# Turning token rows by two full 128-column transposes, and one block for the high channels

## The chip, the cores and the metric

The kernel runs on 1 core of one Trainium2 chip. The metric is the device time of one execution in microseconds, the median of three runs. TensorE (PE) multiplies and transposes, VectorE (DVE), ScalarE (ACT) and GpSimd (POOL) work elementwise, SyncE (SP) issues most DMAs.

## What is computed

The input is 64 sequences of 125 rows with 192 channels. Each goes through a token mixer, two attention layers, a quantised feed-forward layer and a routed one. Cut to its steps:

```python
h = depthwise_conv7(x) + b_dw                    # 192 channels, along the sequence
h = maxpool2(relu(w_pw @ h + b_pw))              # 125 rows become 62
y = layernorm(real(fft2(h)))                     # over rows and channels
y = y + relative_attention(y)                    # 8 heads of 64, values of 96, relative positions
y = y + ternary_feed_forward(layernorm(y))       # 192 to 2 x 512 to 192, quantised
y = y + rotary_attention(layernorm(y))           # 12 heads of 16, 3 key heads
y = y + p * expert(layernorm(y))                 # 1 of 8 experts for each row, 192 to 2 x 512 to 192
```

## The kernel before

**Tiles.** A tile is two sequences: 2 x 62 rows, held as rows 0-61 and 64-125 of 128 partitions. There are 32 tiles. Each passes through stages named `t_` (token mixer), `a_` (first attention), `f_` (feed-forward), `b_` (second attention) and `r_` (routing: choose an expert and scatter the row to DRAM). When all are scattered, a second loop, the experts' steps (`e_`), reads 128 rows of one expert at a time, 34 steps in this execution, and scatters the results to `out`.

**Order.** `overlapped` (L360) gives each engine one list of stages, written out by hand, each with how many turns late it runs. One turn of the loop does one stage of each kind, for different tiles: the attention `a_` of one tile beside the `b_` and `r_` stages of earlier ones. Engines take their list in order and wait on semaphores. TensorE's list begins with `a_project` (3 turns late), `b_transpose`, `a_output`, `b_project`, `a_relative`, and ends with `b_output`, `a_transpose_heads`, `a_transpose`, `f_down`. ScalarE has `f_tanh_gate`, `t_relu`, `r_copy_x`, `b_expo`, `f_square_y`, `t_copy_z`, `a_expo` in a row. VectorE's list begins with `f_residual`, and ends with `t_moments`, `r_choose_one`, `b_normalise`, `t_norm`, `a_normalise`, `r_slots`, `b_residual`.

**The way of the relative scores.** `a_relative` makes them, two copies of ScalarE (`a_copy_rel_odd`, `a_copy_rel_even`, with `f_normalise_in` between them) put them into SBUF, SyncE (`a_skew`, L431 and L436) writes them to DRAM and reads them back shifted with two DMAs into `rel_skew`, and `a_add_relative` adds them to the scores. Right behind these two DMAs, SyncE's `t_load_x` issues the load of a later tile of `x` (L383).

**Rows with channels on partitions.** A product over 192 channels needs them on partitions, 128 and 64. `xpose_rows` (L616) turns channels 0-127 to columns 0-127 of a PSUM bank, and channels 128-191 to rows 0-63 of columns 128-255. `copy_rows` (L962) takes them to SBUF with two copies, one of 128 rows and one of 64. Six stages go this way: `a_`, `b_`, `f_`, `r_` and `e_`, and the heads in `b_transpose_o`. Two of them, `a_copy_x` and `e_copy_x`, copy the 64 high rows twice, to rows 0-63 and 64-127, because their two sets of weights keep the last 64 rows on different halves of the partitions, so that two products over 64 rows lie on different rows of the array.

**The token mixer.** `t_transpose` (L654) turns the two sequences of a tile: two transposes of channels 0-127 and two of 128-191, the latter on rows 0-63. `t_copy_x` (L991) and `t_middle_tap` (L1002) take the high channels of each sequence by a copy of its own, since both go to one tile of 128 rows, `xT_hi`, `conv_hi`. After the convolution, `t_relu` (L1015) fills `hT`, whose third column block holds the high channels of both sequences on different rows; `t_dft` (L677) multiplies the low channels with full width, then each sequence's high channels with half the columns.

**Other lines that the prediction's steps name.** `normalise` (L1093; the operation is L1104) makes `a_in`, `f_in`, `b_in` and the routed row from a residual, with the scale and shift that GpSimd forms. `f_residual` (DVE, L1413) is the first of VectorE's list and makes `res_b`; its moments feed `b_in`. `f_square_y` (ACT, L1140) feeds GpSimd's `f_inv_sqrt_y`, and that VectorE's `f_quantise_y` (L1371 to L1373). `t_moments` takes `stats_t` of the second DFT's result. In a step of the experts VectorE copies the weights (`e_set_low_weights`), then gates (`e_silu`, L1574), which frees the bank of the next products.

## Time and profile before

| | us |
|---|---|
| median of 3 runs | 1147.58 |
| lowest and highest | 1145.1, 1148.45 |
| span of the profiled execution | 1143.6 |
| PE busy (share of the span) | 1027.4 (90%) |
| DVE busy | 823.1 (72%) |
| ACT busy | 767.0 (67%) |
| POOL busy | 392.9 (34%) |

The span goes from the first to the last instruction of one profiled execution; its own device time is not listed beside it, and the three runs lie 1.5 to 4.9 us above it. TensorE's granted clock is at its higher level (2.4 GHz) in nearly all of the span. A busy share is a sum over stages with different limits; which wait ends last in a stage is read from the chain of waits.

### The profile page before, as it was taken

To read this page: it belongs to the slowest core of one execution; us is meant where nothing else is said; L and a number is where in the kernel's file an instruction comes from. 1 tells how busy PE (TensorE), PEld (TensorE's weight loads), DVE (VectorE), ACT (ScalarE), POOL (GpSimd) and SP (SyncE) were. 2 spreads that over 40 slices of the span, in tenths; PEclk is the share of its full clock that TensorE was granted. 3 is DMA by queue.
4 is the path that set the end of the run, shared out by engine and by line. 5 is a ranking of instruction groups with operands and counts; after the bars stand their busy time and mean duration, and the time that the engine had idled before them with its cause. 6 is when DMAs were issued, how large, how long until landed. Compare 5 with 4: busy or idle time off the path is not lost.

```text
span 1143.6 us, 31757 instructions
## 1 busy us (share of the span) xinstructions
PE 1027.4 (90%) x9690; PEld 782.2 (68%) x9723; DVE 823.1 (72%) x2769; ACT 767.0 (67%) x2257; POOL 392.9 (34%) x1193
## 2 busy tenths in 40 slices
PE   3769989999999999999999999999999888999995
PEld 2546666766676666666766666767666677888884
DVE  2547878888888887888888888888887554555553
ACT  2447878877788878887888888878787532333331
POOL 2013333444344433333434434443344211222222
PEclk9989999999999999999999999999999999999999
DMA  6361111111111111111111111111111550122221
GB/s 228 115 174 35 35 42 40 47 40 40 40 40 40 51 47 40 49 46 41 40 40 40 40 40 40 47 40 40 40 42 41 138 175 29 54 61 59 59 58 38
DMA packets 75316, 67.29 MB, mean 59 GB/s; under 512 B 39373, under 2 KB 64752, under 8 KB 75152
## 3 DMA queue, kind: packets, MB, share of 16 engines
q1 hardware_dynamic: 65856, 51.16, 15.4%
q0 software_dynamic: 3680, 9.38, 2.3%
q10 hardware_dynamic: 5744, 6.29, 2.0%
q8 instruction: 20, 0.33, 0.1%
q14 instruction: 16, 0.13, 0.0%
HBM read 36.57 MB, written 30.53 MB: 59 GB/s over the span
## 4 chain that ended last, share of the span: by engine, by line
PE 41%; issue 21%; DMA 11%; DVE 11%; ACT 8%; POOL 3%; SPq 3%; POOLq 1%; DVEq 0%; ACTq 0%
PE bank_a L611 23%; DMA rel_skew<-rel_scores 6%; PE bank_b L611 5%; DMA rel_scores<-rel_tok 5%; PE bank_t L611 5%; PE bank_a L614 4%; PE bank_b L614 3%; ACT a_xT L960 2%; DVE o L1346 2%; PE bank_f L611 1%; DVE res_a L1316 1%; SPq L436 1%; ACT rel_tok L960 1%; ACT f_sq L1140 1%; ACT p L1167 1%
## 5 line engine op out<-in xcount | busy, mean ns | idle before, releaser
L1270 DVE SCALAR_TENSOR_TENSOR conv_lo<-xT_lo,c_taps,conv_lo 128x248 f32<-128x248 f32 x192 | 90.3, 470 | 29.0 <-ACT conv_hi L1011 29.0
L611 PE MATMUL bank_a<-a_xT,c_wq 64*128 64x128 f32 (+1 forms) x512 | 75.2, 289 | 17.8 <-ACT a_xT L960 17.8
L1215 ACT ACTIVATE e_tanh<-bank_a 128x512 f32<-128x512 f32 x34 | 20.3, 597 | 99.8 <-PE bank_a L611 99.8
L611 PEld LDWEIGHTS bank_a<-a_xT,c_wq 64*128 64x128 f32 (+1 forms) x512 | 63.0, 192 | 29.2 <-issue 19.6
L526 POOL TENSOR_TENSOR var_y<-ssq_y,c_eps 128x1 f32<-128x1 f32 x32 | 10.6, 331 | 198.8 <-ACT f_sq L1140 198.8
L611 PE MATMUL bank_a<-e_xT,w_now 128*128 128x128 f32 x544 | 68.8, 280 | 6.9 <-DVE e_gate L1574 1.4
L611 PE MATMUL bank_a<-c_wv,a_xT 64*64 64x384 f32 (+1 forms) x512 | 74.1, 503 | 0.7 <-ACT rel_tok L960 0.7
L611 PEld LDWEIGHTS bank_a<-e_xT,w_now 128*128 128x128 f32 x544 | 63.3, 191 | 15.9 <-issue 13.2
L611 PE MATMUL bank_a<-a_xT,c_wk 64*128 64x128 f32 (+1 forms) x512 | 70.0, 283 | 0.0
L611 PE MATMUL bank_a<-c_wo,oT 128*128 128x192 f32 x384 | 67.8, 326 | 0.0
L1274 DVE SCALAR_TENSOR_TENSOR conv_hi<-xT_hi,c_taps,conv_hi 128x124 f32<-128x124 f32 x192 | 65.4, 341 | 0.0
L611 PEld LDWEIGHTS bank_a<-a_xT,c_wk 64*128 64x128 f32 (+1 forms) x512 | 63.3, 193 | 0.0
L1569 DVE COPY w_now<-w_sb 128x512 f32 x34 | 14.5, 427 | 65.8 <-PE bank_a L611 64.6
L611 PEld LDWEIGHTS bank_a<-c_wo,oT 128*128 128x128 f32 x384 | 61.6, 190 | 0.1
L960 ACT ACTIVATE vBD<-bank_b 64x48 f32<-64x48 f32 x128 | 26.4, 206 | 48.6 <-PE bank_b L611 47.5
L1072 ACT ACTIVATE p<-bank_a,max 128x62 f32<-128x62 f32 x256 | 55.2, 336 | 0.2 <-DVE max L1334 0.2
L611 PE MATMUL bank_a<-rel_skew,ident 128*128 128x496 f32 x64 | 36.0, 643 | 19.4 <-DMA rel_skew<-rel_scores 19.1
L611 PE MATMUL bank_b<-w_sb,e_y 128*128 x272 | 50.0, 327 | 2.0 <-DVE e_row L1589 2.0
L1454 DVE TENSOR_REDUCE max<-bank_b 128x8 f32<-128x496 f32 x32 | 21.6, 674 | 37.5 <-PE bank_b L611 37.5
L601 POOL TENSOR_TENSOR pool_spare<-half 128x1 f32<-128x1 f32 x34 | 6.2, 183 | 121.3 <-DVE e_row L1589 121.3
L611 PEld LDWEIGHTS bank_a<-c_wv,a_xT 64*64 64x64 f32 (+1 forms) x512 | 22.2, 133 | 37.5 <-issue 36.5
L611 PEld LDWEIGHTS bank_b<-w_sb,e_y 128*128 128x128 f32 x272 | 43.4, 190 | 2.4 <-issue 2.3
(270 smaller groups left out, 3130.0 us busy)
## 6 DMA issues: line engine op xcount, KB each, us to landing
rel_scores<-rel_tok SPq DMA_DIRECT2D x32, 492.0 KB, 2.6
rel_skew<-rel_scores SPq DMA_DIRECT2D x64, 124.0 KB, 3.1
x_tok<-in_x SPq DMA_DIRECT2D x32, 187.5 KB
routed<-pad_rows SPq DMA_DIRECT2D x8, 579.0 KB, 5.9
e_rest<-routed SPq DMA_DIRECT2D x34, 97.0 KB, 2.0
e_tok<-routed SPq DMA_DIRECT2D x34, 96.0 KB, 2.0
w_sb<-in_w ACTq DMA_DIRECT2D x2, 1152.0 KB, 11.9
w_sb<-in_w ACTq DMA_DIRECT2D x2, 1024.0 KB, 6.6
```

The lines of the kernel that those rows point to most:

```text
L436: sp.dma_start(rel_skew[TP * b:TP * b + TP, :, :, :].rearrange("p a h s -> p (a h) s"), bass.AP(rel_dram.tensor, b * TP * 2 * RW + T - 1, ...
L611: return nc.tensor.matmul(dst, lhsT, rhs, start=start, stop=stop)
L614: return nc.tensor.transpose(dst, src, ident[0:src.shape[0], 0:src.shape[0]] if idn is None else idn)
L960: return nc.scalar.activation(dst, src, ACT.Copy)
L1072: last = nc.scalar.activation(p0[:, h, 0:T], pa1[:, h * T:(h + 1) * T], ACT.Exp, bias=max0[:, h:h + 1])
L1140: nc.scalar.activation(f_sq[:, :], f_y[:, :], ACT.Square, accum_out=ssq["y"][:, :]).then_inc(var_ready["y"], 1)
L1215: nc.scalar.activation(e_tanh[:, :], pa0[:, :], ACT.Tanh, scale=0.5).then_inc(e_tanhr, 1)
L1270: c.mark(v.scalar_tensor_tensor(conv_lo[:, :, :], xT_lo[:, :, k:k + PAIRS], c_taps[:, 0, k:k + 1], conv_lo[:, :, :], ALU.mult, ALU.add))
L1274: ins = v.scalar_tensor_tensor(conv_hi[:, :], xT_hi[:, k:k + PAIRS], c_taps[:, 1, k:k + 1], conv_hi[:, :], ALU.mult, ALU.add)
L1346: last = v.tensor_tensor(o0[:, :, :].rearrange("p (h a) d -> p h a d", a=2)[:, :, h2, :], heads[h2][:, :, 0:DV], inv0[:, h2, :].unsqueeze( ...
L1454: c.mark(v.tensor_reduce(max1[:, 0:2 * REP], outer, axis=AX.X, op=ALU.max, negate=True))
L1569: v.tensor_copy(w1_now[:, :], weights_of(e, 0)).then_inc(e_lo_set, 1)
```

## The change

Row by row:

- `xpose_rows` and `f_transpose_x` turn channels 0-127 and channels 64-191, both with 128 columns, so all 128 rows of columns 128-255 hold data. `copy_rows` is one copy of 128 x 256, used by all, `a_copy_x` and `e_copy_x` among them.
- Weights with two blocks of rows keep the last 64 rows on rows 64-127 (zeros on rows 0-63), or hold rows 0-127 and 64-191 (`_rows_over`): there, one set of products takes the first block in full and the last 64 rows of the second, the other the second in full and the first 64 rows of the first. The loads of the experts' `w2` follow.
- `x_tok` is loaded by two DMAs: channels 0-127 of both sequences, and channels 128-191 of both side by side. Three transposes instead of four; the high channels of both sequences come out on 128 rows, and `xT_hi` and `conv_hi` are filled by one operation each.
- `hT` gets a fourth block: `t_relu` writes the high channels of each sequence to its own columns (two operations instead of one), and `t_dft` is two products of full width.
- In `b_scores` the third group moves to rows 64-127 and the other bank; VectorE's maximum and shift follow. The rotation's two half products become one.
- The memsets of six tiles at the start go.

```diff
@@ load_x
-                sp.dma_start(x_tok[:, :, :], src.rearrange("b s c -> s b c")).then_inc(x_loaded, 16)
+                for at, part in ((slice(0, 2 * P), slice(0, P)), (slice(2 * P, 2 * D), slice(P, D))):
+                    sp.dma_start(x_tok[:, at].rearrange("s (b c) -> s b c", b=2),
+                                 src[:, :, part].rearrange("b s c -> s b c")).then_inc(x_loaded, 16)
@@ gpsimd
-            for t_ in (kBD, p0, f_xqT, vBD, qT1, kBD_hi, p1, oT1, b_xT, r_xT):
+            for t_ in (kBD, p0, vBD, p1):
@@ xpose_rows
-                xpose(dst[0:KB, P:2 * P], src[:, P:D]).then_inc(sig, 1)
+                xpose(dst[:, P:2 * P], src[:, KB:D]).then_inc(sig, 1)
@@ t_transpose
-                    xpose(pt[:, b * SEQ:(b + 1) * SEQ], x_tok[:, b, 0:P])
-                for b in range(2):
-                    last = xpose(pt[0:KB, (2 + b) * SEQ:(3 + b) * SEQ], x_tok[:, b, P:D])
-                last.then_inc(t_xpose, 1)
+                    xpose(pt[:, b * SEQ:(b + 1) * SEQ], x_tok[:, b * P:(b + 1) * P])
+                xpose(pt[:, 2 * SEQ:3 * SEQ], x_tok[:, 2 * P:2 * D]).then_inc(t_xpose, 1)
@@ t_dft
-                for b in range(2):
-                    mm(pt[b * TP:(b + 1) * TP, 0:D], hT[:, 2, :], c_dft[:, 1 + b, :], start=False).then_inc(t_z, 1)
+                mm(pt[:, 0:D], hT[:, 2:4, :].rearrange("p b s -> p (b s)"), c_dft[:, 1, :], start=False).then_inc(t_z, 1)
@@ a_project
-                        mm(dst[:, hp * P:(hp + 1) * P], w[:, 0, hp * P:(hp + 1) * P], a_xT[:, 0, :], start=hp == 0, stop=False)
+                        mm(dst[:, hp * P:(hp + 1) * P], w[:, kt, hp * P:(hp + 1) * P], a_xT[:, kt, :], start=hp == 0, stop=False)
...
-                    for w, dst, r in ((c_wq0, pa0, slice(0, KB)), (c_wk0, pa2, slice(KB, P))):
+                    for w, dst, kt, r in ((c_wq0, pa0, 1, slice(KB, P)), (c_wk0, pa2, 0, slice(0, KB))):
@@ b_scores
-                groups = ((pb0, 0, 0, kBD_lo, slice(0, KB)), (pb1, 0, 0, kBD_lo, slice(KB, P)), (pb0, REP * T, 1, kBD_hi, slice(0, KB)))
+                groups = ((pb0, 0, 0, kBD_lo, slice(0, KB)), (pb1, 0, 0, kBD_lo, slice(KB, P)), (pb1, REP * T, 1, kBD_hi, slice(KB, P)))
@@ copy_rows
-                copy(dst[:, 0, :], src[:, 0:P])
-                copy(dst[0:KB, 1, :], src[0:KB, P:2 * P]).then_inc(sig, 1)
+                copy(dst[:, :, :].rearrange("p a b -> p (a b)"), src[:, 0:2 * P]).then_inc(sig, 1)
@@ t_copy_x
-                for b in range(2):
-                    last = copy(xT_hi[b * KB:(b + 1) * KB, HALO:HALO + SEQ], pt[0:KB, (2 + b) * SEQ:(3 + b) * SEQ])
-                last.then_inc(t_xT, 1)
+                copy(xT_hi[:, HALO:HALO + SEQ], pt[:, 2 * SEQ:3 * SEQ]).then_inc(t_xT, 1)
@@ t_relu
-                nc.scalar.activation(hT[:, 2, 0:T], pooled[:, 2, :], ACT.Relu, bias=c_bpw[:, 1:2]).then_inc(t_h, 1)
+                for b in range(2):
+                    r = slice(b * KB, (b + 1) * KB)
+                    last = nc.scalar.activation(hT[r, 2 + b, 0:T], pooled[r, 2, :], ACT.Relu, bias=c_bpw[r, 1:2])
+                last.then_inc(t_h, 1)
@@ a_copy_x
-                copy(a_xT[:, 0, :], pa0[:, 0:P])
-                copy(a_xT[0:KB, 1, :], pa0[0:KB, P:2 * P])
-                copy(a_xT[KB:P, 1, :], pa0[0:KB, P:2 * P]).then_inc(a_xTr, 1)
+                copy_rows(a_xT, pa0, a_xTr)
@@ b_rotate
-                c.mark(v.tensor_tensor(rot_s[:, :, 0:hd], qk[:, :, hd:HD],
-                                       c_rope[:, 1:2, 0:hd].broadcast_to([P, n, hd]), ALU.mult))
-                c.link(v.tensor_tensor(rot_s[:, :, hd:HD], qk[:, :, 0:hd],
-                                       c_rope[:, 1:2, hd:HD].broadcast_to([P, n, hd]), ALU.mult))
+                halves = qk.rearrange("p h (a d) -> p h a d", a=2)
+                c.link(v.tensor_tensor(rot_s[:, :, :].rearrange("p h (a d) -> p h a d", a=2), halves[:, :, ::-1, :],
+                                       c_rope[:, 1:2, :].broadcast_to([P, n, HD]).rearrange("p h (a d) -> p h a d", a=2), ALU.mult))
@@ weights
-    out[:, 0], out[:KB, 1] = w[:P], w[P:]
+    out[:, 0], out[KB:, 1] = w[:P], w[P:]
...
+    return np.stack([w[:P], w[KB:]], 1)
```

`t_middle_tap` changes as `t_copy_x`, `b_copy_q` as `copy_rows` (with its scale), `a_project_v` and `e_gate_up` as `a_project`.

## Rows read from the trace of the kernel before

**Rows 1.** Chain of waits, a late turn: start us, us, what.

```profile
514.07 1.10 PE bank_a L611 x2
...
541.40 1.10 PE bank_a L611 x2
...
544.55 0.88 PE bank_t L611 x8
...
545.45 0.05 DVE stats_t L1255
```

**Rows 2.** Chain of waits, a turn in time.

```profile
189.11 0.38 PE bank_a L614 x2
...
189.52 0.43 ACT r_xT L960 x2
...
192.79 0.20 POOL quant_step_y L514
...
193.12 0.23 DVE quant_unit_y L1371
```

**Rows 3.** Waits of the span: us in total, times, longest us.

```profile
PE bank_a L611 <- DMA rel_skew<-rel_scores: 19.1, 19, 5.7
PE bank_a L611 <- ACT a_xT L960: 17.8, 32, 0.8
...
DVE quant_unit_y L1371 <- POOL quant_step_y L514: 6.3, 16, 0.7
```

**Rows 4.** Timeline, the same turn in time: start us, us, instruction.

```profile
189.11 0.33 ACT L1018 ACTIVATE hT<-pooled,c_bpw 128x62 f32<-128x62 f32 x1
...
199.59 0.71 ACT L960 ACTIVATE a_xT<-bank_a 128x128 f32<-128x128 f32 x3
...
202.99 0.55 ACT L1104 ACTIVATE b_in<-res_b,norm_shift_f,rstd_f 128x192 f32<-128x192 f32 x1 [0.69 <-POOL norm_shift_f L543]
...
203.29 0.27 PE L611 MATMUL bank_a<-a_xT,c_wq 64*128 64x128 f32 x1
...
203.67 0.43 PE L614 MATMUL bank_b<-ident,b_in 128*128 128x128 f32 x2
```

**Rows 5.** Groups of ScalarE by form: busy us, mean ns, idle before.

```profile
L960 ACT ACTIVATE oT<-bank_a 128x256 f32<-128x256 f32 x32 | 12.3, 383 | 3.7 <-PE bank_a L614 1.7
```

**Rows 6.** Timeline, the late turn: the first DFT, and VectorE ahead of `stats_t`.

```profile
542.34 0.32 PE L611 MATMUL bank_t<-c_dft,hT 128*128 128x192 f32 x1
542.50 0.32 PE L611 MATMUL bank_t<-c_dft,hT 128*128 128x192 f32 x1
...
543.23 0.28 PE L611 MATMUL bank_a<-c_rw,r_xT 128*128 128x8 f32 x1
...
545.20 0.16 DVE L1373 TENSOR_TENSOR qscale_y<-inv_unit_y,rstd_y 128x1 f32<-128x1 f32 x1
```

**Rows 7.** Groups of TensorE by form: both transposes of `k_rep`.

```profile
L614 PE MATMUL bank_b<-ident,k_rep 128*128 128x128 f32 x32 | 8.7, 273 | 0.0
...
L614 PE MATMUL bank_b<-ident,k_rep 128*64 128x128 f32 x32 | 8.7, 273 | 0.0
```

**Rows 8.** The tile `rel_skew` at 536 to 542 us, then at 861 to 867.

```profile
DMA to landing us min/median/max: 3.0/3.4/3.9
...
DMA to landing us min/median/max: 3.0/3.1/3.1
```

**Rows 9.** Timeline, a step of the experts.

```profile
1046.13 0.68 DVE L1574 SCALAR_TENSOR_TENSOR e_gate<-e_tanh,bank_a 128x512 f32<-128x512 f32 x1
...
1046.93 1.86 PEld L611 LDWEIGHTS bank_a<-e_xT,w_now 128*128 128x128 f32 x16 [0.38 <-issue]
```

**Rows 10.** Chain of waits, the start.

```profile
21.94 0.43 SPq L419
22.42 4.33 DMA x_tok<-in_x
...
58.85 0.46 ACT conv_hi L1011
```

More of the change, by code:

```diff
@@ L351, in load_weights @@
         def load_weights(queue, es, landed):
-            for part, src, r in ((0, w1, slice(0, KB)), (1, w2, slice(KB, P))):
-                queue.dma_start(w_sb[:, es, part, :], src[es, 0:P, :].rearrange("e p n -> p e n")).then_inc(landed, 16)
-                queue.dma_start(w_sb[r, es, 2, :], src[es, P:D, :].rearrange("e p n -> p e n")).then_inc(landed, 16)
+            for part, src, rows, r, rest in ((0, w1, slice(0, P), slice(KB, P), slice(P, D)),
+                                             (1, w2, slice(KB, D), slice(0, KB), slice(0, KB))):
+                queue.dma_start(w_sb[:, es, part, :], src[es, rows, :].rearrange("e p n -> p e n")).then_inc(landed, 16)
+                queue.dma_start(w_sb[r, es, 2, :], src[es, rest, :].rearrange("e p n -> p e n")).then_inc(landed, 16)
         block = ctx.enter_context(nc.Block())
@@ L930, in e_gate_up @@
                 pe.wait_ge(e_lo_set, 2 * j + 2)
-                sides = ((w1_now, pa0, slice(0, KB), e_gated, e_g), (w2_now, pa1, slice(KB, P), e_yr, e_u))
+                sides = ((w1_now, pa0, 0, slice(KB, P), e_gated, e_g), (w2_now, pa1, 1, slice(0, KB), e_yr, e_u))
                 blocks = [slice(c * P, (c + 1) * P) for c in range(HID1 // P)]
-                for w, dst, r, freed, sig in sides:
+                for w, dst, kt, r, freed, sig in sides:
                     after_previous(pe, freed, j)
                     for c in blocks:
-                        mm(dst[:, c], w[:, c], e_xT[:, 0, :], start=c is blocks[0], stop=False)
+                        mm(dst[:, c], w[:, c], e_xT[:, kt, :], start=c is blocks[0], stop=False)
                 pe.wait_ge(e_hi_set, j + 1)
                 for c in blocks:
-                    for w, dst, r, freed, sig in sides:
-                        last = mm(dst[:, c], w12_hi_now[r, c], e_xT[r, 1, :], start=False, stop=c is blocks[-1])
+                    for w, dst, kt, r, freed, sig in sides:
+                        last = mm(dst[:, c], w12_hi_now[r, c], e_xT[r, 1 - kt, :], start=False, stop=c is blocks[-1])
                         if c is blocks[-1]:
@@ L1008, in t_middle_tap @@
                                      ACT.Identity, scale=tap[:, 0, :], bias=bias[:, 0, :])
-                for b in range(2):
-                    r = slice(b * KB, (b + 1) * KB)
-                    last = nc.scalar.activation(conv_hi[r, :], pt[0:KB, (2 + b) * SEQ:(2 + b) * SEQ + PAIRS],
-                                                ACT.Identity, scale=tap[r, 1, :], bias=bias[r, 1, :])
-                last.then_inc(t_mtap, 1)
+                nc.scalar.activation(conv_hi[:, :], pt[:, 2 * SEQ:2 * SEQ + PAIRS],
+                                     ACT.Identity, scale=tap[:, 1, :], bias=bias[:, 1, :]).then_inc(t_mtap, 1)
             def t_relu(m):
@@ L1201, in e_copy_x @@
                 act.wait_ge(e_xpose, j + 1)
-                copy(e_xT[:, 0, :], pt[:, 0:P])
-                copy(e_xT[0:KB, 1, :], pt[0:KB, P:2 * P])
-                copy(e_xT[KB:P, 1, :], pt[0:KB, P:2 * P]).then_inc(e_xTr, 1)
+                copy_rows(e_xT, pt, e_xTr)
             def e_set_high_weights(j):
```

64 lines of the change are left out of this document (29 added, 35 removed).

## The prediction

> **What bounds the kernel now.** I read the totals first (the table above), where TensorE is busy most of the time; that is a share, not a limit. So I went on to turns of the tile loop in the chain of waits, then to the timeline of the links that the change touches. The loop has 32 tiles, and a turn takes about 27 us: TensorE adds the shifted scores at 514.07 and again at 541.40 [rows 1]. The chain shows two kinds of turn.
>
> In a **late turn** [rows 1] the shifted scores come back from DRAM after TensorE has run out of other work. They arrive, TensorE adds them at 541.40, runs on to the end of the second DFT at 545.43, VectorE starts `stats_t` at 545.45, and from there VectorE works through its list in order. In a **turn in time** [rows 2] DMA has no part. ScalarE copies the routed row (`r_xT`), takes the exponential and squares `f_y`; GpSimd forms the step, and VectorE waits for it (`quant_unit_y`). The waits [rows 3] count the two: 19 turns in which TensorE waits for the scores, and 16 in which VectorE waits for the step; some have both. Of the 29 settled turns I count 17 as late and 12 as in time.
>
> Both kinds go on alike [rows 4]: VectorE's list ends in the next turn's `res_b`; GpSimd and ScalarE make `b_in` of it, and TensorE's `b_transpose` needs that. The reader should compare two ends: `b_in` is done at 202.99 + 0.55 = 203.54, the last of the attention's projections start at 203.29, and `b_transpose` starts at 203.67. Two paths arrive together, one through `b_in`, one through `a_xT` and the projections. From there TensorE runs its order without a gap that matters, to the next scores.
>
> **The change part by part.** The time is summed against the span of the profiled execution, 1143.6 us. The median of the runs is 1147.58, so 4.0 us lie around it by the median (1.5 to 4.9 by the lowest and highest run); I add the same 4.0 to the result.
>
> *The copy of `a_xT`.* Three copies, 0.71 us in a row [rows 4], become one of 128x256. `oT` has that shape and takes 0.383 us [rows 5]. So the projections can start 0.71 - 0.38 = 0.33 us earlier. But they end at `b_transpose`, which waits for `b_in`, and nothing on the way to `b_in` changes: `res_b` comes from VectorE's own list. What is late next is `b_in`. The gain there lies within the 0.13 us from its end to the start of `b_transpose`. A wait by itself can take as little as 0.02 (545.43 to 545.45, the end of the DFT to `stats_t` [rows 1]), which leaves 0.11, or all of the 0.13, which leaves nothing. I take 0.07 us a turn, about the middle; over 29 turns **-2.0 us** (0 to -3.2). If `b_in` were not a bound, it would be 0.33 us a turn; that is a rival.
>
> *The DFT over channels.* Two full and four half-wide passes become four full ones. The full passes start at 542.34 and 542.50, 0.16 apart, and the router's product at 543.23 [rows 6]: 0.89 us now, 4 x 0.16 = 0.64 afterwards, 0.25 less. Only late turns have it on the path, and there VectorE's preceding operation, `qscale_y`, ends at 545.20 + 0.16 = 545.36 [rows 6], 0.09 before `stats_t`. `stats_t` needs nothing of it, so the two can overlap: the gain is at least 0.09 and at most 0.25. I take the middle, 0.17. 17 late turns x 0.17 = **-2.9 us** (bounds -1.5 and -4.2).
>
> *The ReLU.* Two operations become three, since the high channels of the two sequences go to different columns. It stands right ahead of `r_xT` on ScalarE. The second now starts at 189.11 and lasts 0.33 [rows 4], and `r_xT` starts at 189.52, when TensorE's transpose has ended [rows 2]. A third ReLU ends at 189.44 + 0.33 = 189.77 if nothing overlaps, and makes `r_xT` 0.25 late; 0 is the other bound. I take 0.17, nearer the upper end, since ScalarE has no gap there but operations in a row overlap somewhat. The merged copy of `r_xT` gives back 0.43 - 0.38 = 0.05. In turns in time this is on the path: +0.12 us x 12 = **+1.4 us** (bounds -0.05 and +0.20 a turn, so -0.6 and +2.4). In late turns the step is covered: `quant_unit_y` waits there for VectorE's own list.
>
> *The other copies.* `f_xqT`, `b_xT`, `oT1`, `qT1` go from two copies to one (0.05 us each), `xT_hi` and `conv_hi` from two to one. Their readers on TensorE come later in its order than the copies end; VectorE's convolution starts a little sooner, but its list is then held by the projections. The cover is TensorE's order; without it they would be worth 0.05 us each (0.43 - 0.38, as for `r_xT`), the last two as much as one copy's 0.4. I cost them at nothing in the loop.
>
> *Transposes.* The second of each pair turns 128 columns instead of 64. Of `k_rep` both widths take the same mean, 273 ns [rows 7]: I take 0. The upper bound is a second half twice as long: of a pair's 0.38 us [rows 2] some 0.19 more, on the path for `r_transpose` in 12 turns and for `b_transpose` in 29, 41 x 0.19 = +7.8; no row is near it. `x_tok` needs three instead of four, covered by VectorE's list.
>
> *Scores, rotation, row halves.* In `b_scores` the third group moves to the other bank and rows; the same number of products, and VectorE reads the same two blocks, in the other order: 0. Rotation has one operation fewer, some 0.05 us, covered by TensorE's pointwise products: 0 in the loop.
>
> *The load of x.* One DMA of 187.5 KB in 768-byte rows becomes two, of 512 and 256 bytes a row, twice the pieces. SyncE issues it right after the two reads of the scores, so it can disturb them. The later of the two lands after 3.9 us in the turn that adds at 541.40, and after 3.1 near the loop's end, where no load follows [rows 8]. But TensorE waits for the scores in only 19 turns [rows 3], and the load follows in nearly all, so the load by itself does not decide it. I take 0 for the split; bounds: all reads as good as the best, some 0.5 us in 17 turns (-8.5), or all worse than the worst (rival). By the Trainium skill ("DMA: Bandwidth & Descriptors", Specifications) transfers want at least 512 bytes a piece, and below that the engine reads, modifies and writes; by it the 256-byte part runs below line rate, which lengthens the load and speaks against this edit. No run here shows that part yet, and the load has most of a turn until its transpose; by this rule alone the sum would stay as it is, unless the reads suffer.
>
> *Experts.* ScalarE's `e_xT` loses two copies a step, but a step is held elsewhere [rows 9]: TensorE's next weights load at 1046.93, when VectorE's `e_gate` (1046.13 + 0.68 = 1046.81) has freed the bank. The transpose that gets wider lies in TensorE's slack. 0 for 34 steps, except 0.3 us at the first.
>
> *Start and end.* Before the loop settles, SyncE issues one more DMA ahead of the weights, and a second for the next tile: `x_tok` was issued at 22.42 and took 4.33 us [rows 10]. One issue costs 0.43 (L419, same rows). The second piece costs nothing if bytes decide, and at most the load's 4.33 over again; I take +0.1, near the lower end, since the bytes are the same. Less 0.19 for the missing transpose (half of the pair in rows 2) and 0.33 for `a_xT`: 0. In the next two turns the chain runs through `a_xT` and both copies of `conv_hi`, 0.46 us for the second [rows 10], so 0.33 + 0.4 each: **-1.4 us** (0 to -1.6). In the last tiles small copies and the rotation are exposed: **-0.7**, bounds 0 and -1.5. Removed memsets and one third less of the DFT's table are covered by the load of the weights.
>
> Sum: -2.0 - 2.9 + 1.4 - 1.4 - 0.7 - 0.3 = **-5.9 us**, 1137.7 for the span, 1141.7 with the 4.0 around it: **1142 us**, 0.5% faster. About 0.3% (3.4 us) is what a measurement of this kernel can tell from no change.
>
> **The rivals.**
> - *The projections' head start reaches the loop.* For it: TensorE waits for `a_xT` in every one of 32 turns, 17.8 us in all [rows 3]. Against it: the two ends of `b_in` and of the projections [rows 4]. It decides if `b_in` comes more than 0.2 us sooner. It gives another 0.33 - 0.07 = 0.26 us x 29 = -7.5: 1134 us. Chance 0.12.
> - *It cancels.* If the scores are in time in nearly all turns, the DFT gives nothing and the ReLU costs 0.12 x 29 = +3.5; with -2.0 and -2.4 from the ends that is -0.9: 1146.7 us. For it: the turns in time are nearly as frequent as the late ones [rows 3], and every earlier copy gives DMA more room. Chance 0.25.
> - *Slower: the reads of the scores land late in every turn.* Place: the second read, with 500 pieces of the load behind it instead of 250. Price: say it lands at 4.1 us, 1.0 above the best where the worst is now 0.8 above it. A turn in time becomes 0.9 late (TensorE is ready 0.1 after the best), of which 0.12 + 0.16 is covered: +0.6 x 12 = +7.2. A late one, now between 3.4 and 3.9, lands some 0.5 later: +0.5 x 17 = +8.5. With -2.9, -2.0 and -2.4 that is +8.4: 1156 us. It decides once the second read takes 3.9 us in every turn. For it: the read with no load of x behind it, near the loop's end, landed after 3.1 [rows 8]. Against it: 13 turns of 32 without a wait for the scores, most with the load [rows 3]. The rule above on small pieces is what would lengthen it. Chance 0.17.
> - That the change isn't what it says can't be: widths and counts are fixed in the program.
>
> **How the numbers follow.** Forecast 0.46, rivals 0.12, 0.25, 0.17. Of the forecast's 0.46 some 0.06 falls within 0.3%, since its terms' bounds reach above -3.4. Faster 0.46 - 0.06 + 0.12 = 0.52; same 0.25 + 0.06 = 0.31; slower 0.17. The range, 1133 to 1153, leaves out most of the last rival and the lower edge of the first, and holds the unknown terms of the others.
>
> **What would show it.** Right: `a_xT` one copy of 0.38 us, and TensorE now waiting for `b_in` at `b_transpose` by 0.3 to 0.5 us a turn; the DFT at 0.64 us with `stats_t` right behind `qscale_y`; `r_xT` later after TensorE's transpose, by some 0.15; the experts' steps as before. Wrong: no wait for `b_in` (first rival); `quant_unit_y` waiting in far more than 16 turns (second); second reads of 3.9 us or more in most turns (third); or a step of the experts that moves at all.

## The result, and the profile after

The changed kernel takes 1152.43 us in the median (1148.81 to 1159.88, 16 runs) against 1147.46 for the kernel before in the same series: a ratio of 1.0044, 95% interval 1.0027 to 1.0062. It is slower by 0.44%, a little more than the 0.3% that a measurement here can tell from nothing. The forecast was 1142, faster. That 1152.4 still lies inside the forecast's range (1133 to 1153) is luck: what took it there is in none of the range's terms. The profiled execution has a span of 1150.0 us against 1143.6, at the same granted clock (0.990 against 0.989).

ScalarE did get shorter, which is what the merged copies were to do: 719.7 us against 767.0. The page after, part 1:

```profile
PE 1007.9 (88%) x9594; PEld 782.2 (68%) x9627; DVE 829.7 (72%) x2737; ACT 719.7 (63%) x1933; POOL 390.4 (34%) x1187
```

Where the time came from is seen first in the issues of the scores' write, one in each turn (the timeline of SyncE). Between the 7th and the 31st lie 24 settled turns. Before, then after:

```profile
209.75 0.34 SPq L431 DMA_DIRECT2D rel_scores<-rel_tok  x1
...
858.62 0.35 SPq L431 DMA_DIRECT2D rel_scores<-rel_tok  x1
```

```profile
209.40 0.35 SPq L434 DMA_DIRECT2D rel_scores<-rel_tok  x1
...
864.25 0.35 SPq L434 DMA_DIRECT2D rel_scores<-rel_tok  x1
```

The first of the two comes 0.35 us sooner, and then 24 turns take 654.85 instead of 648.87: +5.98 of the span's +6.4. The loss of this profiled execution is in the settled loop, a quarter of a microsecond in each turn.

The waits after (engine, tile and line, who ended the wait: us in all, times, longest) tell which wait grew:

```profile
ACT b_in L1099 <- POOL norm_shift_f L546: 68.8, 32, 3.4
...
PE bank_b L617 <- ACT b_in L1099: 25.4, 30, 1.9
PE bank_a L614 <- DMA rel_skew<-rel_scores: 21.1, 22, 6.5
...
DVE quant_unit_y L1364 <- POOL quant_step_y L517: 10.0, 25, 0.7
...
PE bank_a L614 <- ACT a_xT L960: 6.5, 27, 0.5
```

Against [rows 3], TensorE waits for `a_xT` 6.5 us instead of 17.8: the merged copy arrives early, as planned. In return it waits for `b_in` at `b_transpose` 25.4 us in 30 turns. Before, that wait was there once, and another one was there in every turn (waits before):

```profile
DVE conv_lo L1270 <- ACT conv_hi L1011: 29.0, 32, 8.9
...
ACT b_in L1104 <- POOL norm_shift_f L543: 24.2, 29, 3.4
...
PE bank_b L614 <- ACT b_in L1104: 1.7, 1, 1.7
```

VectorE used to wait for ScalarE's `conv_hi` ahead of its convolution, 0.26 us in the mean of the settled turns. After the change only 3 such waits are left (18.6 us, at the start). Until then, this wait had kept VectorE idle while GpSimd formed `var_f` and `neg_mean_f`, the first two of its four operations on the way to `b_in`. The timeline of a turn in time before, from `res_b` on; its `b_in` is the row at 202.99 of [rows 4]:

```profile
200.51 0.42 DVE L1413 SCALAR_TENSOR_TENSOR res_b<-bank_f,dequant_y,res_f 128x192 f32<-128x192 f32 x1 [0.48 <-issue]
...
201.36 0.18 DVE L1257 BATCH_NORM_AGGREGATE meanvar_f<-stats_f 128x2 f32<-128x6 f32 x1
...
201.63 0.18 POOL L537 TENSOR_TENSOR var_f<-meanvar_f,c_eps 128x1 f32<-128x1 f32 x1 [0.65 <-DVE meanvar_f L1257]
...
201.77 0.18 POOL L538 TENSOR_TENSOR neg_mean_f<-meanvar_f,c_eps 128x1 f32<-128x1 f32 x1
201.78 0.48 DVE L1270 SCALAR_TENSOR_TENSOR conv_lo<-xT_lo,c_taps,conv_lo 128x248 f32<-128x248 f32 x1 [0.24 <-ACT conv_hi L1011]
202.03 0.66 POOL L541 TENSOR_TENSOR rstd_f<-var_f,half 128x1 f32<-128x1 f32 x1
```

And a turn after:

```profile
554.86 0.42 DVE L1406 SCALAR_TENSOR_TENSOR res_b<-bank_f,dequant_y,res_f 128x192 f32<-128x192 f32 x1 [0.48 <-issue]
...
555.72 0.18 DVE L1250 BATCH_NORM_AGGREGATE meanvar_f<-stats_f 128x2 f32<-128x6 f32 x1
...
555.81 0.46 DVE L1263 SCALAR_TENSOR_TENSOR conv_lo<-xT_lo,c_taps,conv_lo 128x248 f32<-128x248 f32 x1
555.99 0.33 POOL L540 TENSOR_TENSOR var_f<-meanvar_f,c_eps 128x1 f32<-128x1 f32 x1 [0.63 <-DVE meanvar_f L1250]
556.18 0.34 DVE L1267 SCALAR_TENSOR_TENSOR conv_hi<-xT_hi,c_taps,conv_hi 128x124 f32<-128x124 f32 x1
556.27 0.30 POOL L541 TENSOR_TENSOR neg_mean_f<-meanvar_f,c_eps 128x1 f32<-128x1 f32 x1
...
556.44 0.47 DVE L1263 SCALAR_TENSOR_TENSOR conv_lo<-xT_lo,c_taps,conv_lo 128x248 f32<-128x248 f32 x1
...
556.65 0.69 POOL L544 TENSOR_TENSOR rstd_f<-var_f,half 128x1 f32<-128x1 f32 x1
...
557.64 0.55 ACT L1099 ACTIVATE b_in<-res_b,norm_shift_f,rstd_f 128x192 f32<-128x192 f32 x1 [2.20 <-POOL norm_shift_f L546]
...
558.32 0.44 PE L617 MATMUL bank_b<-ident,b_in 128*128 128x128 f32 x2 [0.89 <-ACT b_in L1099]
```

The reader should look at what VectorE does while GpSimd forms `var_f`. Before, it is idle until 201.78, and `var_f` and `neg_mean_f` take 0.18 us each. After, the convolution has begun at 555.81, and they take 0.33 and 0.30. Each ends 0.05 us behind the VectorE operation that it started in: `var_f` at 556.32, `conv_lo` at 556.27; `neg_mean_f` at 556.57, `conv_hi` at 556.52. From `res_b` to `b_in` it is 2.48 us before (202.99 - 200.51) and 2.78 after (557.64 - 554.86). The groups by line show that this holds over 32 turns, and that its mirror image does (count, busy us, mean ns, idle before). Before:

```profile
L541 POOL TENSOR_TENSOR rstd_f<-var_f,half 128x1 f32<-128x1 f32 x32 | 20.4, 637 | 2.5
...
L537 POOL TENSOR_TENSOR var_b<-meanvar_b,c_eps 128x1 f32<-128x1 f32 x32 | 11.5, 360 | 6.3 <-issue 6.2
...
L538 POOL TENSOR_TENSOR neg_mean_f<-meanvar_f,c_eps 128x1 f32<-128x1 f32 x32 | 5.8, 181 | 0.0
L537 POOL TENSOR_TENSOR var_f<-meanvar_f,c_eps 128x1 f32<-128x1 f32 x32 | 5.8, 180 | 24.2 <-DVE meanvar_f L1257 24.0
```

After:

```profile
L544 POOL TENSOR_TENSOR rstd_f<-var_f,half 128x1 f32<-128x1 f32 x32 | 21.7, 678 | 2.5
...
L540 POOL TENSOR_TENSOR var_f<-meanvar_f,c_eps 128x1 f32<-128x1 f32 x32 | 10.2, 319 | 23.2 <-DVE meanvar_f L1250 22.9
L541 POOL TENSOR_TENSOR neg_mean_f<-meanvar_f,c_eps 128x1 f32<-128x1 f32 x32 | 9.3, 291 | 0.0
...
L540 POOL TENSOR_TENSOR var_b<-meanvar_b,c_eps 128x1 f32<-128x1 f32 x32 | 6.4, 199 | 6.2 <-issue 6.2
```

`var_f` went from 180 to 319 ns and `neg_mean_f` from 181 to 291. `var_b`, the same operation a little later, had the convolution beside it before and took 360; now it lies beside `qr`, which reads PSUM, and takes 199. The routed row that needs `var_b` is made most of a turn later; `b_in`, which needs `var_f`, is what TensorE waits for.

The other signs: the reads of the scores, issue to landing (least, median, most), are as they were, 2.7/3.1/4.2 before, with the load of `x` in two pieces behind them:

```profile
DMA to landing us min/median/max: 2.8/3.1/4.8
```

And the ReLU, the routed row and the DFT over channels after:

```profile
542.53 0.39 ACT L1011 ACTIVATE hT<-pooled,c_bpw 128x124 f32<-128x124 f32 x1
542.82 0.69 ACT L1014 ACTIVATE hT<-pooled,c_bpw 64x62 f32<-64x62 f32 x2
...
543.53 0.38 ACT L960 ACTIVATE r_xT<-bank_a 128x256 f32<-128x256 f32 x1
...
544.66 0.81 PE L614 MATMUL bank_t<-c_dft,hT 128*128 128x192 f32 x4
...
545.31 0.51 PE L614 MATMUL bank_a<-c_rw,r_xT 128*128 128x8 f32 x4
```

### The profile page after: what moved, and what is told of

The parts are those of the page before. It is cut to its first block, busy times and chain, and to the rows that moved or that the text cites. A ratio compares the mean times of both kernels' runs of the same rounds, so it can differ in the third digit from the quotient of the medians.

```text
span 1150.0 us, 31268 instructions
## 1 busy us (share of the span) xinstructions
PE 1007.9 (88%) x9594; PEld 782.2 (68%) x9627; DVE 829.7 (72%) x2737; ACT 719.7 (63%) x1933; POOL 390.4 (34%) x1187
## 4 chain that ended last, share of the span: by engine, by line
PE 32%; issue 24%; DVE 16%; ACT 11%; POOL 8%; DMA 6%; SPq 2%; DVEq 1%; POOLq 1%; ACTq 0%
PE bank_a L614 16%; PE bank_b L614 6%; PE bank_t L614 4%; PE bank_b L617 3%; DMA rel_skew<-rel_scores 2%; DMA rel_scores<-rel_tok 2%; PE bank_f L614 2%; ACT p L1162 2%; POOL rstd_f L544 2%; DVE o L1339 2%; ACT f_tanh L1131 1%; ACT b_in L1099 1%; ACT f_sq L1135 1%; ACT hT L1014 1%; POOL rstd_y L515 1%
## 5 line engine op out<-in xcount | busy, mean ns | idle before, releaser
L1263 DVE SCALAR_TENSOR_TENSOR conv_lo<-xT_lo,c_taps,conv_lo 128x248 f32<-128x248 f32 x192 | 89.7, 467 | 18.6 <-ACT conv_hi L1006 18.6
L1099 ACT ACTIVATE b_in<-res_b,norm_shift_f,rstd_f 128x192 f32<-128x192 f32 x32 | 17.5, 547 | 68.8 <-POOL norm_shift_f L546 68.8
L614 PE MATMUL bank_a<-rel_skew,ident 128*128 128x496 f32 x64 | 36.9, 658 | 21.4 <-DMA rel_skew<-rel_scores 21.1
```

What stands on the lines that cost most here:

```text
L614: return nc.tensor.matmul(dst, lhsT, rhs, start=start, stop=stop)
L1099: nc.scalar.activation(dst, src, ACT.Identity, scale=rstd[k][:, :], bias=shift[k][:, :]).then_inc(done, 1)
L1263: c.mark(v.scalar_tensor_tensor(conv_lo[:, :, :], xT_lo[:, :, k:k + PAIRS], c_taps[:, 0, k:k + 1], conv_lo[:, :, :], ALU.mult, ALU.add))
```

## The experiments

To read them all alike, I cut a turn into three legs, each a mean over the 24 settled turns of one profiled execution: from the issue of the write to `res_b` (leg 1, with the scores' way and VectorE's list), from `res_b` to `b_in` (leg 2, with GpSimd's four operations), from `b_in` to the next issue (leg 3). "Repeats" is the turn that occurs most often to within 0.01 us, a turn in which nothing came late; where too few agree, the shortest group. The ratio is that to the kernel before, measured beside each.

| kernel | leg 1 | leg 2 | leg 3 | 24 turns | repeats | ratio, 95% interval |
|---|---|---|---|---|---|---|
| before | 17.78 | 2.49 | 6.77 | 648.87 | 26.65 | 1 |
| after | 17.74 | 2.79 | 6.76 | 654.85 | 27.12 | 1.0044 (1.0027 to 1.0062) |
| e1_conv_after_mean | 17.68 | 2.40 | 6.95 | 648.75 | 26.98 | 0.9983 (0.9969 to 0.9996) |
| e3_mean_on_vector | 17.63 | 2.40 | 6.76 | 642.82 | 26.74 | 0.9949 (0.9923 to 0.9974) |
| e4_tokens_alone | 17.62 | 2.79 | 6.76 | 652.14 | 26.97 | 1.0089 (1.0060 to 1.0118) |
| e5_tokens_undone | 17.84 | 2.78 | 6.76 | 656.95 | 27.12 | 1.0034 (1.0013 to 1.0054) |
| e6_old_relu_dft | 17.68 | 2.78 | 6.76 | 653.28 | 26.98 | 1.0103 (1.0065 to 1.0141) |
| e7_fin_after_scores | 18.12 | 2.39 | 6.33 | 644.12 | 26.75 | 0.9877 (0.9844 to 0.9911) |
| e8_before_mean_on_vector | 17.76 | 2.50 | 6.78 | 648.78 | 26.7 | 1.0012 (0.9988 to 1.0036) |
| e9_dft_alone | 17.96 | 2.49 | 6.77 | 653.34 | 26.98 | 1.0012 (0.9988 to 1.0035) |
| e10_mean_and_fin | 18.05 | 2.40 | 6.33 | 642.77 | 26.74 | 0.9866 (0.9844 to 0.9888) |
| e11_after_fin | 18.04 | 2.79 | 6.33 | 651.80 | 27.12 | 0.9971 (0.9957 to 0.9986) |
| e12_before_fin | 17.97 | 2.49 | 6.34 | 643.07 | 26.67 | 0.9926 (0.9901 to 0.9950) |
| e13_hold_old_relu_dft | 17.67 | 2.39 | 6.95 | 648.31 | 26.83 | 1.0009 (0.9988 to 1.0030) |
| e14_before_mean_and_fin | 17.92 | 2.50 | 6.35 | 642.51 | 26.66 | 0.9921 (0.9897 to 0.9945) |
| e15_mean_fin_old_relu | 18.01 | 2.40 | 6.33 | 641.66 | 26.59 | 0.9893 (0.9868 to 0.9918) |

The theory to begin with: the convolution, freed from its wait, runs beside GpSimd's operations and slows them, and `b_in`, which was already as late as the projections, comes later still. The main rival: the load of `x` in two pieces, or anything else in the new layout, holds the turn.

**e1: the convolution put back where it was.** One wait of VectorE on GpSimd's semaphore:

```diff
                     dve.wait_ge(t_mtap, m + 1)
+                    if not isinstance(m, int) or 0 <= m - 3 < TILES:
+                        dve.wait_ge(var_eps["f"], 3 * (m - 3) + 2)
```

> The changed kernel, with VectorE's convolution held until GpSimd has formed var_f and neg_mean_f, as it came out by itself in the kernel before. Theory (the convolution, started earlier by the shorter copies, runs beside GpSimd's operations and slows them): var_f and neg_mean_f fall from 0.32 and 0.29 back to 0.18 us each, b_in starts 0.25 us sooner in a turn, times 29 is 7.3 us: 1145 us, ratio to the kernel before 0.998. Rival 1 (the two loads of x, or anything else of the changed layout, holds the turn): no part of that moves, ratio 1.004 as for the changed kernel. Rival 2 (VectorE's own list is the bound): the added wait costs 0.4 us a turn, 1164 us, ratio 1.015.

Measured 0.9983, 1144.2 us in the median, 0.6% below the changed kernel. One turn of its timeline:

```profile
551.16 0.18 POOL L540 TENSOR_TENSOR var_f<-meanvar_f,c_eps 128x1 f32<-128x1 f32 x1 [0.63 <-DVE meanvar_f L1250]
551.30 0.18 POOL L541 TENSOR_TENSOR neg_mean_f<-meanvar_f,c_eps 128x1 f32<-128x1 f32 x1
551.51 0.50 DVE L1265 SCALAR_TENSOR_TENSOR conv_lo<-xT_lo,c_taps,conv_lo 128x248 f32<-128x248 f32 x1 [0.45 <-POOL neg_mean_f L541]
551.56 0.57 POOL L544 TENSOR_TENSOR rstd_f<-var_f,half 128x1 f32<-128x1 f32 x1
...
552.43 0.55 ACT L1099 ACTIVATE b_in<-res_b,norm_shift_f,rstd_f 128x192 f32<-128x192 f32 x1 [1.82 <-POOL norm_shift_f L546]
```

The two operations are back at 0.18, and leg 2 is shorter by 0.39. An added wait made the kernel faster, and the rival, of which nothing was touched, is out as the main cause. Leg 3 grew by 0.19, which I had not foreseen; e7 follows that up.

**e3: the two operations moved to VectorE**, behind its own aggregate, so that nothing can run beside them; they go from GpSimd's `scale_and_shift` for `f`:

```diff
                 moments(c, "f", res_b[:, :])
+                dve.wait_ge(var_ready["f"], m + 1)
+                v.tensor_scalar(var["f"][:, :], mv["f"][:, 1:2], EPS, None, ALU.add).then_inc(var_eps["f"], 1)
+                v.tensor_scalar(neg_mean["f"][:, :], mv["f"][:, 0:1], -1.0, None, ALU.mult).then_inc(var_eps["f"], 1)
```

> The changed kernel, with var_f and neg_mean_f formed by VectorE right behind its aggregate, two operations of about 0.16 us, and only the power and the product left on GpSimd. Theory (b_in sets the turn): GpSimd's 0.6 us before the power go, some 0.4 of VectorE come in, and the 0.27 us from the aggregate's end to GpSimd's start shrink; b_in starts about 0.5 us sooner than in the changed kernel, and TensorE can use at most the 0.83 us that it waits at b_transpose; 0.5 x 29 is 14.5: 1138 us, ratio to the kernel before 0.992. Rival (b_in only ends a wait that would end there anyway, by VectorE's list or by the loads): ratio 1.004, as for the changed kernel, or above it by VectorE's 0.3 us a turn, 1.012.

Measured 0.9949. Leg 2 falls by 0.39, somewhat less than 0.5, with leg 3 as in the changed kernel, and TensorE's wait for `b_in` falls from 25.4 us to this (waits of e3):

```profile
PE bank_b L618 <- ACT b_in L1100: 14.2, 26, 1.5
```

**e4: a part of the change that should hurt by itself.** The kernel before, with the hunks `load_x`, `t_transpose`, `t_copy_x` and `t_middle_tap`:

```diff
-                for b in range(2):
-                    r = slice(b * KB, (b + 1) * KB)
-                    last = nc.scalar.activation(conv_hi[r, :], pt[0:KB, (2 + b) * SEQ:(2 + b) * SEQ + PAIRS],
-                                                ACT.Identity, scale=tap[r, 1, :], bias=bias[r, 1, :])
-                last.then_inc(t_mtap, 1)
+                nc.scalar.activation(conv_hi[:, :], pt[:, 2 * SEQ:2 * SEQ + PAIRS],
+                                     ACT.Identity, scale=tap[:, 1, :], bias=bias[:, 1, :]).then_inc(t_mtap, 1)
```

> The kernel before, with the token mixer's input side of the change alone: two loads of x, three transposes, one copy of xT_hi, one conv_hi. Everything else is as before. Theory: ScalarE ends conv_hi some 0.6 us sooner, VectorE's convolution starts without a wait beside GpSimd, var_f and neg_mean_f take 0.3 us each, b_in comes 0.2 to 0.3 us later, and nothing is given back: 0.25 x 29 is 7 us, 1154 us, ratio 1.006. Rival (the two loads disturb the reads of the scores): also slower, but with reads that land after 3.9 us or more, and var_f at 0.18. Rival (neither): ratio 0.999 to 1.0.

Measured 1.0089, even more than expected. GpSimd's groups by line:

```profile
L539 POOL TENSOR_TENSOR var_f<-meanvar_f,c_eps 128x1 f32<-128x1 f32 x32 | 9.8, 307 | 24.5 <-DVE meanvar_f L1252 24.3
L540 POOL TENSOR_TENSOR neg_mean_f<-meanvar_f,c_eps 128x1 f32<-128x1 f32 x32 | 9.2, 288 | 0.0
```

Fewer and shorter operations on ScalarE, and leg 2 is 0.30 longer. Legs 1 and 3 are not, so in the settled turns the two loads of `x` do nothing to the scores' way. The settled turns account for 3.3 of the 7.1 us by which the profiled span is longer (1150.7 against 1143.6); what lies outside them is not explained.

**e5: the same part taken out of the changed kernel** (the hunks of e4 reversed, one load of `x`):

```diff
-                for at, part in ((slice(0, 2 * P), slice(0, P)), (slice(2 * P, 2 * D), slice(P, D))):
-                    sp.dma_start(x_tok[:, at].rearrange("s (b c) -> s b c", b=2),
-                                 src[:, :, part].rearrange("b s c -> s b c")).then_inc(x_loaded, 16)
+                sp.dma_start(x_tok[:, :, :], src.rearrange("b s c -> s b c")).then_inc(x_loaded, 16)
```

> The changed kernel, with the same input side undone: one load of x, four transposes, two copies of xT_hi, two of conv_hi. Theory: the merged a_xT still brings conv_hi forward by 0.33 us against the kernel before, which is more than the 0.27 us that VectorE waited, so the convolution still starts beside GpSimd, var_f and neg_mean_f stay near 0.3 us, and the time stays above the kernel before: 1150 to 1153 us, ratio 1.003 to 1.005. Rival (the two loads of x are the cause): ratio 0.995 to 1.0.

Measured 1.0034, as the theory said, and with one load of `x` the kernel stays slower than before:

```profile
L538 POOL TENSOR_TENSOR var_f<-meanvar_f,c_eps 128x1 f32<-128x1 f32 x32 | 9.5, 297 | 24.9 <-DVE meanvar_f L1255 24.8
```

Either half of the change alone takes the 0.26 us away that VectorE had to wait. The cost is paid once, whichever does it.

**e6: the ReLU and the DFT as before**, in the changed kernel:

```diff
-                for b in range(2):
-                    r = slice(b * KB, (b + 1) * KB)
-                    last = nc.scalar.activation(hT[r, 2 + b, 0:T], pooled[r, 2, :], ACT.Relu, bias=c_bpw[r, 1:2])
-                last.then_inc(t_h, 1)
+                nc.scalar.activation(hT[:, 2, 0:T], pooled[:, 2, :], ACT.Relu, bias=c_bpw[:, 1:2]).then_inc(t_h, 1)
...
-                mm(pt[:, 0:D], hT[:, 2:4, :].rearrange("p b s -> p (b s)"), c_dft[:, 1, :], start=False).then_inc(t_z, 1)
+                for b in range(2):
+                    mm(pt[b * TP:(b + 1) * TP, 0:D], hT[:, 2, :], c_dft[:, 1 + b, :], start=False).then_inc(t_z, 1)
```

> The changed kernel, with the DFT over channels and the ReLU as before: two ReLU operations, two full and four half-wide passes. In the changed kernel VectorE waits for quant_step_y in 25 turns of 32, 0.4 us each, so the third ReLU is on the path there and the shorter DFT is not: I expect quant_step_y 0.15 to 0.25 us sooner and the turn 0.1 to 0.2 us shorter, 1147 to 1149.5 us, ratio to the kernel before 1.000 to 1.003. Rival (the prediction's own terms for the two edits, 2.9 us gained and 1.4 lost): undoing them costs 1.5 us, 1153.9, ratio 1.006.

A miss: 1.0103, slower still. Yet the turn that repeats is 26.98, 0.14 shorter, as expected, and 24 turns are 1.6 us shorter than in the changed kernel. What is longer lies ahead of them: the first six turns took 176.98 us in the profiled execution against 169.48. Most of that is one turn, 32.87 us against 27.55, in which TensorE's granted clock fell; the end of the next section comes back to it.

**e7: what the hold of e1 cost.** e1, with `f_in` moved on ScalarE:

```diff
-                (2, a_copy_rel_odd), (3, f_normalise_in), (2, a_copy_rel_even), (2, a_bias_qw), (3, f_round_x),
+                (2, a_copy_rel_odd), (2, a_copy_rel_even), (3, f_normalise_in), (2, a_bias_qw), (3, f_round_x),
```

> The changed kernel with the convolution held until var_f and neg_mean_f are formed (as in e1_conv_after_mean), and on ScalarE f_in moved behind the second copy of rel_tok. In that run the issue of the scores' write came 1.70 us after the first copy of rel_tok, against 1.51 in the changed kernel, since f_in between the copies waited for VectorE's res_f by way of norm_shift_a. Theory (that is what the hold cost): the second copy no longer waits, 0.19 us and, as f_in is no longer between them, up to 0.5 us a turn come off the path: 0.19 x 29 is 5.5, 1139 us, ratio 0.994. Rival (f_x then comes late on VectorE and holds the key blocks): ratio 0.998 or above.

Measured 0.9877, below the 0.994 expected. Leg 3 falls from 6.95 to 6.33, and the repeating turn from 26.98 to 26.75. With `f_in` moved and no hold (e11), leg 3 is 6.33 as well, from 6.76: the move by itself gives 0.43, and the hold's 0.19 is gone. So the hold had put VectorE's `res_f` on the way of the scores, through `norm_shift_a` and `f_in` between the two copies.

**e8: e3's edit in the kernel before.**

> The kernel before, with var_f and neg_mean_f formed by VectorE (as in e3_mean_on_vector). b_in comes about 0.4 us sooner, but the projections still end where they did, and b_transpose started 0.13 us after b_in: the gain is at most 0.13 a turn, 0 to 3.8 us: 1142 to 1146 us, ratio 0.997 to 1.0. What separates it from e3_mean_on_vector is then what the change is worth where b_in holds neither of the two. Rival (b_in alone was the bound before, not two paths together): 0.4 x 29 is 11.6 us, 1135 us, ratio 0.990.

Measured 1.0012: no gain, but not for the reason that I gave. `b_in` did not come sooner at all (leg 2 is 2.50): the power starts 0.15 us earlier and now meets the start of the convolution, 0.82 us instead of 0.66 in the mean of the settled turns. So it says nothing of what lies behind `b_in`, and once more that GpSimd's time depends on what VectorE does beside it.

**e9: the ReLU and the DFT of the change, in the kernel before** (the hunks of e6 the other way round).

> The kernel before, with the DFT over channels and the ReLU of the change alone. The prediction's terms: 2.9 us gained in late turns, 1.4 lost in turns in time: 1144.7 us, ratio 0.9987. Rival (the third ReLU costs more, since the turns that it lengthens by quant_step_y are most): slower by 0.1 us in some 20 turns, 1148 us, ratio 1.002. var_f stays at 0.18 us in either case, since nothing ahead of the convolution is shortened.

Measured 1.0012, interval 0.9988 to 1.0035: not told from no change, and the prediction's 0.9987 lies outside by a hair. The settled turns speak against a gain: 653.34 us, +4.5, all of it in leg 1.

**e11 and e12: the move of `f_in` alone**, in the kernel after and in the kernel before.

> The changed kernel with f_in behind the second copy of rel_tok and nothing else. f_in did not wait between the copies there. Theory: the write comes 0.45 us sooner and late turns become turns in time, 27.11 us each instead of 27.24 in the median: 0.13 x 29 is 4 us, 1148 us, ratio 1.000 to 1.002; var_f and neg_mean_f stay at 0.3 us and b_in late. Rival (late scores are what holds the changed kernel): 0.45 x 29 is 13 us, ratio 0.993.

> The kernel before with the same move of f_in and nothing else. Its turns in time take 26.65 us and its median turn 27.02; without late scores they come near 26.7: 0.3 x 29 is 9 us, ratio 0.992, and against e11_after_fin the change is then worse by 0.4 us a turn, 1.0 per cent, more than the 0.44 measured. Rival (late turns have another cause): ratio 0.999.

Measured 0.9971 and 0.9926. e12 came as expected; e11 is faster than its 1.000 to 1.002, though its settled turns, 3 us shorter than in the changed kernel, are near the 4 expected. With the scores a little earlier most turns repeat (19 and 14 of 24 to within 0.02 us), and this gives the cleanest comparison of the change: 27.12 against 26.67, +0.45 us for a turn in which nothing is late. The difference in time is 0.45%, not the 1.0 that I expected; in 24 settled turns it is 651.80 against 643.07, 8.7 us or 0.8% of the span, so the rest has come back outside them (the first six turns took 166.41 us against 171.96).

**e13: e1 and e6 together.**

> The changed kernel with the convolution held until var_f and neg_mean_f are formed (as in e1_conv_after_mean) and the DFT over channels and the ReLU as before (as in e6_old_relu_dft). In e6_old_relu_dft the turns in time took 26.98 us against 27.11. Theory (the third ReLU costs 0.14 us in each turn in time, the long DFT only bears on late ones): turns of 26.85 against 26.99, a median of 24 settled turns, 0.14 x 29 is 4 us, ratio 0.995 if the first turns are as in e1_conv_after_mean, 0.998 if the long DFT makes as many turns late as it did before. Rival (the DFT's shorter passes matter more): ratio 1.000 or above.

The turn that repeats is 26.83 against 26.98, 0.15 less, as the theory said. The time, 1.0009, is above both numbers expected and is the rival's figure; its interval overlaps with that of e1.

**e10, e14 and e15: both fixes, in the change, in the kernel before, and in the change without its ReLU and DFT.** The fixes are e3's edit and e7's move of `f_in`, without the hold of e1.

> The changed kernel with var_f and neg_mean_f formed by VectorE (as in e3_mean_on_vector) and f_in behind the second copy of rel_tok (as in e7_fin_after_scores). The write of the scores is issued about 0.45 us sooner in a turn, which helps turns in which the scores come late, but e3_mean_on_vector had hardly any left: 17 of its settled turns took 26.74 us to the hundredth. Theory (a turn in time runs through quant_step_y, and ScalarE has the same work before it): as e3_mean_on_vector, ratio 0.993 to 0.996. Rival (the write sets the turn): 0.45 x 29 is 13 us less than there, ratio 0.984.

> The kernel before with the two edits of e10_mean_and_fin: var_f and neg_mean_f formed by VectorE, f_in behind the second copy of rel_tok. The difference to e10_mean_and_fin is the change alone, with GpSimd's delay and the late scores out of the way of both. Theory (the settled turns are then equal, 26.67 us here and 26.74 there, and the change is worth nothing in them): 24 settled turns of 641 to 643 us, ratio 0.990 to 0.993. Rival (the shorter a_xT brings its 0.33 us a turn once b_in no longer holds): the settled turns here are longer by 0.2 us or more, 26.9 and above, 647 us, ratio 0.996.

> e10_mean_and_fin with the ReLU and the DFT over channels as before. Theory (the third ReLU costs 0.14 us in each turn in time, as in e6_old_relu_dft and e13_hold_old_relu_dft): turns of 26.60 us against 26.74, 0.14 x 29 is 4 us, ratio 0.983 to 0.985 if the scores stay in time. Rival (the longer DFT matters, as the whole times of e6_old_relu_dft and e13_hold_old_relu_dft came out above the kernels that they are to be compared with): ratio 0.989 or above.

e10 measured 0.9866, faster than expected and nearer the rival's 0.984; its settled turns (642.77) are those of e3 (642.82), as the theory said, so what came on top lies outside them. e14 measured 0.9921, with settled turns of 642.51 as the theory said: with the same two fixes in both kernels, the change is worth nothing in the settled loop. In the whole time it is worth something: 0.9866 against 0.9921, intervals apart. Where these 0.5% lie the two profiles don't show: 5.25 of the 5.8 us between their spans lie ahead of the settled turns, but most of that is one turn of e14, its slowest execution, in which TensorE waited 2.00 us for the scores and its granted clock stood at 0.50 from 164 to 170 us (31.88 us against 26.70). The shorter `a_xT` does not bring its 0.33 us there, for TensorE still waits for `b_in` in e10 as it does in e3. e15 shows the third ReLU's price for the third time, 26.59 against 26.74, and again a time above that of the kernel with the new DFT (0.9893 against 0.9866, intervals overlap), which is its rival's figure.

e10 and e7 beat both kernels of this case, by more than 1% in the median. What does most of it is GpSimd's operations out of the convolution's way and the scores written sooner: e14 has both without the change and gives 0.9921. The rest of e10's gain comes with the change.

## Why the prediction was wrong, step by step

- **"VectorE's convolution starts a little sooner, but its list is then held by the projections ... I cost them at nothing in the loop."** This step failed. The start was as said (18.69 us after the issue of the write instead of 19.09, means of the settled turns), and the list was indeed held later, but I asked only who waits for the convolution, not what runs beside it. In the same words about `a_xT`, "nothing on the way to `b_in` changes", this is what was wrong: two GpSimd operations on that way became 0.14 and 0.11 us longer, the power 0.04. Leg 2 grew by 0.30 us, 7.2 us in 24 turns. e1, e3, e4 and e5 show it from four sides. The rows to price it stood in the trace of before: `var_b`, beside the convolution, 360 ns, and `var_f`, beside an idle VectorE, 180.
- How the one delays the other: `var_f` and `neg_mean_f` end 0.05 us behind the `conv_lo` and `conv_hi` in which they started, and where the power and the convolution were released together (e1) it took 0.57 us instead of 0.69. By the Trainium skill ("SBUF — State Buffer", "SBUF: two separate sides") VectorE and GpSimd share a pair of ports by an exclusive lock: a VectorE operation with two inputs in SBUF and a GpSimd operation that reads SBUF don't use it together, and the one that starts first keeps it to its end. The ends of `var_f` and `neg_mean_f` agree with it. e1 does not show who came first: `conv_lo` is recorded as starting 0.05 us ahead of the power (551.51 and 551.56), and yet neither took much longer than elsewhere (0.50 and 0.57 us, against 0.46 for `conv_lo` and 0.55 for the power of `rstd_b` in the changed kernel).
- **The copy of `a_xT`, -0.07 us a turn.** That `b_in` is late next was right: e4, where `b_in` alone comes 0.30 us later, has a repeating turn that is 0.32 longer. The gain was mis-sized: leg 3, where it would show, moved by 0.01. The 0.13 us from the end of `b_in` to `b_transpose`, which the forecast shared out, was no room to gain: it is 0.13 in the mean before and 0.12 after, where TensorE waits for nothing but `b_in`. That wait, forecast at 0.3 to 0.5 us a turn, became 0.85 in the mean (25.4 us in 30 turns), about the forecast's part with the 0.30 from above on top.
- **The DFT, -2.9 us, and the ReLU, +1.4.** The DFT got shorter as forecast: from its first product to the router's it takes 0.65 us (544.66 to 545.31) instead of 0.89. The ReLU was mis-sized: `r_xT` starts 0.34 us behind the end of TensorE's transpose instead of 0.04, in the mean of the settled turns, and that is 0.30 later where 0.25 was taken as the most. What arrives in a turn is less: inside the changed kernel three pairs (e6 to after, e13 to e1, e15 to e10) give 0.14, 0.15 and 0.15. That this is near the 0.17 taken is luck. Wrong, too, was the count of turns: `quant_unit_y` now waits in 25 turns of 32 instead of 16. That was the second rival's sign; its condition, scores in time in nearly all turns, did not come (TensorE waits for them 22 times, 21.1 us, after 19 times and 19.1), but scores that come late cost less, as the longer ScalarE list fills the room. If the lateness is what a turn takes over the repeating one, 24 turns lost 648.87 - 24 x 26.67 = 8.8 us to it before and 654.85 - 24 x 27.12 = 4.0 after. By themselves the two edits cost 4.5 us in 24 turns of the kernel before (e9) and 1.6 in the changed one (e6), where the two terms made a gain. That leg 1 moved by -0.04 us a turn, near their -0.05 (-1.5 in 29 turns), is luck, out of other parts.
- **The third rival** had the right sign and the wrong place. Reads of 3.9 us or more in most turns were its test; they landed within 3.7 in 28 of 32, and e5 with one load of `x` is as slow.
- **The load, the experts, the start.** The load was put at 0 and is. The experts' steps take 4.92 us in both traces. The first six turns and what lies ahead of them gained 0.35 us where -1.4 was forecast, and what follows the 31st write took 285.75 us instead of 284.98 where the end's -0.7 and the experts' -0.3 were.

The parts of a turn in which nothing is late add up: 26.67 before, 0.30 for GpSimd's delay (leg 2), 0.15 for the ReLU, makes 27.12.

Why the third ReLU costs 0.31 us a turn in the kernel before (e9, 26.98 against e12's 26.67) and 0.15 in the changed one can be read from the turns that repeat. Without it, GpSimd's `var_y` starts beside VectorE's `f_gate` and ends 0.05 us behind it, after 0.31 to 0.33 us; with it, `var_y` starts later, past most or all of `f_gate`, and takes 0.19. So some 0.14 us comes back by the very meeting that cost `var_f` its time. In the kernel before, ScalarE's `f_sq` had come 0.45 us later, which leaves 0.32 at `quant_step_y`; in the changed one it comes 0.30 later, as without the third ReLU it starts there right behind the end of VectorE's `f_y`, which it needs (0.03 us), and that leaves 0.15.

What stays open: e6, e13 and e15, with the old ReLU and DFT, have shorter settled turns and yet longer times than their counterparts. For e6 and e13 the profiles show a part of it. In one of the first turns TensorE waited 3.00 us (e6) and 2.15 us (e13) for the scores; behind this wait its granted clock was at the lower level (0.50, 1.2 GHz) from 168 to 176 us in e6 and from 136 to 138 in e13, and the turns took 32.87 and 29.76 us. The same turns of the changed kernel and of e1, at a clock of 1.00, took 27.55 and 27.36. The mean clock of all runs points the same way for these two (0.978 in e6 against 0.986 in the changed kernel, 0.983 in e13 against 0.987 in e1), but not for e15 (0.985, as e10). Whether the old DFT makes such late scores more frequent was not settled; single traces differ by several us there (first six turns: 165.7 to 177.0 us over all these kernels).

## What to carry to other kernels

A wait that ends on one engine is a start on another: when an edit removes an idle stretch, list what ran beside that stretch on the other engines, above all short GpSimd operations on the way to the bound, and look for a row where the same operation runs with company. Where two paths end together, shortening one gains nothing, and whatever delays the other costs its full price. Small operations that the bound hangs on belong where nothing can run against them; moving two of them took 12.0 us off 24 turns of the changed kernel (654.85 to 642.82). In the kernel before, where they ran beside an idle VectorE, the same move gave nothing (648.87 to 648.78, e8).
